# Operands of 8 and 16 rows widened to 72 and 128 rows in a decoder layer, with a new order of calls

## What was changed

The constants `selc` and `bsel` and the tiles `bpart`, `nm2` and `nmr` become taller or wider; what was added holds zeros, set by two fills on GpSimd and by the constants themselves. Besides this, the lists of calls of all engines and of the DMA issues are put in another order (a few lines of it are shown; the calls themselves stay the same).

```diff
+MROWS = 72
-        selc = sb("selc", [16, 8], BF16)
+        selc = sb("selc", [MROWS, 8], BF16)
-        bpart = sb("bpart", [8, D], F16)
-        bsel = sb("bsel", [8, 4], F16)
+        bpart = sb("bpart", [P, D], F16)
+        bsel = sb("bsel", [P, 4], F16)
-        nm2 = sb("nm2", [P, 2, 16], BF16)
-        nmr = sb("nmr", [16, 2, P], BF16)
+        nm2 = sb("nm2", [P, 2, MROWS], BF16)
+        nmr = sb("nmr", [MROWS, 2, P], BF16)
-        ps_m = ps_z[0:16, 0:64].bitcast(BF16)
+        ps_m = ps_z[0:MROWS, 0:64].bitcast(BF16)
 # GpSimd
+            def all_zeros():
+                prep.link(pool.memset(bpart[:], 0.0))
+                prep.link(pool.memset(nm2[:], 0.0))
+                assert prep.k == PG_ZERO
 # VectorE, bias_parts
+                dve.wait_ge(prep_g, PG_ZERO)
-                stt(bpart[:], bhigh, bm[:, 0:1], braw, ALU.mult, ALU.subtract).then_inc(bias_v, 1)
+                stt(bpart[0:8], bhigh, bm[:, 0:1], braw, ALU.mult, ALU.subtract).then_inc(bias_v, 1)
 # TensorE: proj_k, proj_v, proj_q, out_proj
-                mm(ps_k[t], bsel[:, 1:2].to_broadcast([8, P]), bpart[:], start=True, stop=False)
+                mm(ps_k[t], bsel[:, 1:2].to_broadcast([P, P]), bpart[:], start=True, stop=False)
-                    mm(o, bpart[:, f], bsel[:, 2:3].to_broadcast([8, S]), start=True, stop=False)
+                    mm(o, bpart[:, f], bsel[:, 2:3].to_broadcast([P, S]), start=True, stop=False)
-                mm(ps_q[b][t], bsel[:, 0:1].to_broadcast([8, P]), bpart[:], start=True, stop=False)
+                mm(ps_q[b][t], bsel[:, 0:1].to_broadcast([P, P]), bpart[:], start=True, stop=False)
-                mm(bank, bsel[:, 3:4].to_broadcast([8, P]), bpart[:], start=True, stop=False)
+                mm(bank, bsel[:, 3:4].to_broadcast([P, P]), bpart[:], start=True, stop=False)
 # TensorE: att_shifted
-                    mm(dst, selc[:, row:row + 1].to_broadcast([16, P]), nmr[:, u % 2], start=start, stop=False,
+                    mm(dst, selc[:, row:row + 1].to_broadcast([MROWS, P]), nmr[:, u % 2], start=start, stop=False,
 # SyncE, the order of the loads
             load_x(0)
-            load_window()
-            load_biases()
             load_x(1)
             stage(0)
+            load_biases()
+            stage(1)
+            load_window()
+            load_taps()
             load_ctx(0)
-            load_taps()
             load_masks()
-            stage(1)
+            stage(2)
             load_ctx(1)
-            stage(2)
             stage(3)
 # TensorE, a stretch of the new order
             traj_sums(1)
+            proj_k(0, 0)
+            proj_k(0, 1)
+            heads_k(0, 0, 0)
+            heads_k(0, 0, 1)
             traj_sum(0, 0)
             traj_sum(0, 1)
-            proj_k(0, 0)
-            proj_k(0, 1)
-            traj_window(1)
             proj_v(0)
 # constants
-    sel = np.concatenate([np.eye(8), np.eye(8)]).astype(np.float32)
-    bsel = -np.concatenate([np.eye(4), np.eye(4)]).astype(np.float16)
+    sel = np.concatenate([np.eye(8), np.eye(8), np.zeros((MROWS - 16, 8))]).astype(np.float32)
+    bsel = -np.concatenate([np.eye(4), np.eye(4), np.zeros((P - 8, 4))]).astype(np.float16)
```

More of the change, by code:

```diff
@@ L282, in decoder_layer @@
         PV_NORM, PV_GT = 3, 5
-        PG_LEN, PG_ONES, PG_IDENT = 4, 5, 6
+        PG_LEN, PG_ONES, PG_ZERO, PG_IDENT = 4, 5, 7, 8
         WV_SUM, WV_SCALE = 1, 3
@@ L362, in _ @@
             load_x(0)
-            load_window()
-            load_biases()
             load_x(1)
             stage(0)
+            load_biases()
+            stage(1)
+            load_window()
+            load_taps()
             load_ctx(0)
-            load_taps()
             load_masks()
-            stage(1)
+            stage(2)
             load_ctx(1)
-            stage(2)
             stage(3)
             stage(4)
+            stage(6)
             stage(5)
-            stage(6)
             stage(7)
             stage(8)
+            stage(9)
             stage(10)
-            stage(9)
             stage(11)
@@ L488, in _ @@
             all_ones()
+            all_zeros()
             lengths(0)
             lengths(1)
-            ctx_low(0)
+            unit_half()
             split_low(0)
@@ L494, in _ @@
             split_low(1)
+            ctx_low(0)
+            rstd_traj(0)
+            split_low(2)
+            weights(1)
             ctx_low(1)
[L496 to L499, removed]
             rstd_traj(1)
@@ L747, in _ @@
             guide_parts()
-            diff_high(0)
             squares(0)
             traj_tanh(0)
+            diff_high(0)
             squares(1)
-            bias_high()
-            diff_high(1)
+            own_high(0)
             traj_tanh(1)
             traj_exp(0)
-            ctx_high(0)
-            own_high(0)
+            diff_high(1)
             weights_high(0)
             split_high(0)
+            split_high(1)
             window_high(0)
+            bias_high()
+            ctx_high(0)
             traj_exp(1)
             own_high(1)
-            split_high(1)
             weights_high(1)
[L765 to L769, removed]
             proj_high("k", 0, 0)
             proj_high("k", 0, 1)
+            heads_even("k", 0, 0)
+            split_high(2)
+            heads_even("k", 0, 1)
+            ctx_high(1)
+            split_high(3)
+            traj_norm(0)
+            window_high(1)
+            proj_high("k", 1, 0)
+            proj_high("k", 1, 1)
+            heads_even("k", 1, 0)
             proj_high("x", 0, 0)
             proj_high("x", 0, 1)
[L774 to L777, removed]
             weight_mean(0)
-            heads_even("k", 1, 0)
-            proj_high("k", 1, 1)
             weight_mean(1)
             weight_mean(2)
-            weight_mean(3)
+            traj_norm(1)
             proj_high("q", 0, 0)
@@ L787, in _ @@
             heads_even("k", 1, 1)
+            att_rowmax(0)
             proj_high("x", 1, 0)
             heads_even("q", 0, 1)
-            att_rowmax(0)
-            proj_high("x", 1, 1)
+            weight_mean(3)
             att_exp(0, 0)
@@ L794, in _ @@
             att_exp(0, 2)
+            att_evict(0)
             att_rowmax(1)
-            att_evict(0)
+            proj_high("x", 1, 1)
+            att_rowmax(2)
+            att_high(0)
+            quantise(0)
+            quantise(1)
+            proj_high("q", 1, 0)
+            proj_high("q", 1, 1)
             att_exp(1, 0)
@@ L799, in _ @@
             att_exp(1, 2)
-            quantise(0)
-            quantise(1)
             quantise(2)
-            proj_high("q", 1, 0)
-            att_rowmax(2)
-            proj_high("q", 1, 1)
+            att_exp(2, 0)
+            heads_even("q", 1, 0)
             att_evict(1)
-            att_exp(2, 0)
-            att_high(0)
-            heads_even("q", 1, 0)
+            quantise(3)
+            att_rowmax(3)
             att_exp(2, 1)
@@ L812, in _ @@
             heads_even("q", 1, 1)
-            att_rowmax(3)
-            quantise(3)
-            att_high(1)
             att_exp(3, 0)
             att_exp(3, 1)
-            att_evict(2)
             att_exp(3, 2)
             weight_mean(4)
+            att_evict(2)
             att_evict(3)
+            att_high(1)
+            weight_mean(5)
+            att_high(2)
             att_rowmax(4)
-            att_high(2)
-            weight_mean(5)
             att_high(3)
@@ L829, in _ @@
             att_exp(4, 1)
+            att_exp(4, 2)
             mid_norm(0, 0)
             mid_norm(0, 1)
-            att_exp(4, 2)
-            quantise(4)
+            att_rowmax(5)
             att_evict(4)
-            att_rowmax(5)
-            x_ints(0)
             att_exp(5, 0)
             att_exp(5, 1)
-            att_rowmax(6)
-            att_high(4)
             att_exp(5, 2)
-            att_exp(6, 0)
+            x_ints(0)
             x_high(0)
             att_evict(5)
+            att_rowmax(6)
+            quantise(4)
+            att_rowmax(7)
+            x_transposed(0, 0)
+            x_transposed(0, 1)
+            att_exp(6, 0)
             att_exp(6, 1)
             att_exp(6, 2)
-            x_transposed(0, 0)
-            x_transposed(0, 1)
-            att_evict(6)
[L850 to L855, removed]
+            att_exp(7, 0)
+            quantise(5)
+            att_exp(7, 1)
+            att_exp(7, 2)
+            up_centre(0, 0)
+            att_high(4)
+            att_high(5)
+            att_evict(6)
+            att_evict(7)
             up_centre(0, 1)
-            att_high(5)
+            up_centre(0, 2)
             att_high(6)
-            att_evict(7)
-            up_centre(0, 2)
             att_high(7)
+            quantise(6)
+            quantise(7)
+            silu(0, 0)
             up_centre(0, 3)
[L863 to L866, removed]
             mid_norm(1, 0)
             mid_norm(1, 1)
-            up_centre(0, 5)
```

(250 more changed lines are left out.)

## What the kernel has to compute

```python
x = layernorm(x + trajectories(x, G))          # windows of 8 differences, softmax against G
q, k, v = x @ Wq.T + bq, ctx @ Wk.T + bk, ctx @ Wv.T + bv
q, k, v = (a.reshape(B, 16, S, 32) for a in (q, k, v))
s = where(causal, -inf, q @ k.T / sqrt(32))    # per head, 256 x 256
x = layernorm(x + reshape(softmax(s) @ v) @ Wp.T + bp)
h = bit_linear(x, w1)                          # 8-bit rows, weights -1, 0, 1; 512 -> 2048
h = silu(depthwise_conv1d(h, conv_w, conv_b))  # 3 taps along the sequence
x = layernorm(x + bit_linear(h, w2))           # 2048 -> 512
```

## Where the time went without the edit

| what | value |
|---|---|
| device time, median of 3 runs | 222.53 us (222.51 to 223.54) |
| profiled execution, its own time | 222.79 us |
| span of its slowest core (core 4) | 221.0 us |
| spans of the 8 cores | 217.8 to 221.0 us |
| PE (TensorE) busy | 185.1 us, 84% |
| DVE (VectorE) busy | 147.6 us, 67% |
| ACT (ScalarE) busy | 151.3 us, 68% |
| POOL (GpSimd) busy | 55.5 us, 25% |
| chain that ended last | PE 73%, DVE 13%, ACT 6%, DMA 4%, issue 2% |

### Profiler output for the unedited kernel

One profiled execution on the slowest core, in us unless ns is written; L12 is line 12 of the kernel. 1 busy time (PEld: TensorE's weight loads), 2 busy tenths in 40 slices (PEclk: granted clock), 3 DMA queues, 4 the chain that ended last, 5 costly groups with the idle time before them and its releaser, 6 DMA issues.

```text
span 221.0 us, 3978 instructions; the slowest of 8 cores (217.8 to 221.0 us)
## 1 busy us (share of the span) xinstructions
PE 185.1 (84%) x1530; PEld 120.8 (55%) x1530; DVE 147.6 (67%) x312; ACT 151.3 (68%) x215; POOL 55.5 (25%) x85
## 2 busy tenths in 40 slices
PE   0259298999999999999999889999959998469960
PEld 0237173475757486647554557784647997344420
DVE  0385868715721479286866857569799989993971
ACT  2463839851789275797896989958888584375652
POOL 0103296987460000001212110021300001703342
PEclk9999759999999999999999999999999999959995
DMA  5999952250504000057640000000000000000022
GB/s 114 276 338 271 307 182 90 102 190 3 193 9 184 0 0 3 0 186 221 218 141 0 4 0 3 4 0 3 0 0 0 3 1 0 0 3 0 0 95 95
DMA packets 9026, 17.89 MB, mean 81 GB/s; under 512 B 1064, under 2 KB 2600, under 8 KB 8496
## 3 DMA queue, kind: packets, MB, share of 16 engines
q1 hardware_dynamic: 9008, 17.65, 25.2%
HBM read 16.60 MB, written 1.05 MB: 80 GB/s over the span
## 4 chain that ended last, share of the span: by engine, by line
PE 73%; DVE 13%; ACT 6%; DMA 4%; issue 2%; SPq 1%; POOL 0%; DVEq 0%; POOLq 0%; ACTq 0%
PE ps_y L1442 5%; PE ps_f L1643 5%; DVE work L1133 4%; PE ps_o L1584 4%; DMA work<-in_xn 4%; PE ps_y L1541 3%; PE ps_x L1643 3%; PE ps_f L1669 3%; PE ps_x L1669 3%; PE ps_o L1424 2%; PE ps_x L1611 2%; PE ps_f L1463 2%; PE ps_z L1424 2%; PE ps_f L1611 2%; PE ps_f L1372 2%; PE ps_x L1372 2%
## 5 line engine op out<-in xcount | busy, mean ns | idle before, releaser
L441 POOL TENSOR_TENSOR parts<-oT,parts 128x256 f16<-128x256 f32 x8 | 6.1, 763 | 73.7 <-ACT parts L525 73.7
L1070 DVE TENSOR_REDUCE nmax<-ps_x 128x2 f32<-128x512 f32 (+1 forms) x24 | 15.9, 683 | 5.5 <-PE ps_x L1517 5.1
L395 POOL TENSOR_TENSOR sm<-sm,halves 128x1 f32<-128x1 f32 (+1 forms) x14 | 9.7, 696 | 32.7 <-DVE sm L948 23.2
L449 POOL TENSOR_TENSOR work<-work,on 128x1024 f32<-128x1024 f32 x3 | 8.1, 2707 | 38.7 <-ACT on L525 38.7
L1643 PE MATMUL ps_f<-ctxb,w 128*128 128x256 f16 x128 | 15.2, 273 | 2.9 <-DVE work L1133 2.9
L541 ACT ACTIVATE q8a<-rawb,wsc 128x2048 int8<-128x2048 f32 x8 | 15.7, 1990 | 0.2 <-DVE wsc L932 0.2
L1133 DVE SCALAR_TENSOR_TENSOR work<-ps_f,taps,work 128x255 f32<-128x255 f32 x32 | 13.8, 476 | 2.1 <-ACT work L700 1.8
L535 ACT ACTIVATE junk8a<-rawb 128x2048 int8<-128x2048 f32 x8 | 15.2, 1901 | 0.0
L1643 PEld LDWEIGHTS ps_f<-ctxb,w 128*128 128x128 fp8e4 x128 | 12.2, 98 | 5.3 <-DVE work L1133 3.4
L921 DVE TENSOR_SCALAR w<-q8a 128x2048 fp8e4<-128x2048 int8 x8 | 9.7, 1216 | 4.6 <-ACT q8a L541 4.5
L1442 PE MATMUL ps_y<-parts,wv 128*128 128x256 f16 x96 | 11.9, 273 | 0.0
(11 more groups left out here) (265 smaller groups left out, 498.5 us busy)
## 6 DMA issues: line engine op xcount, KB each, us to landing
rawb<-in_w1T SPq DMA_DIRECT2D x4, 1024.0 KB, 5.6
rawb<-in_w2T SPq DMA_DIRECT2D x4, 1024.0 KB, 6.9
xin<-in_x SPq DMA_DIRECT2D x2, 512.0 KB, 6.3
work<-in_xn SPq DMA_DIRECT2D x2, 512.0 KB, 8.1
rawb<-in_WkT SPq DMA_DIRECT2D x1, 1024.0 KB, 10.5
ctxb<-in_ctxT SPq DMA_DIRECT2D x2, 512.0 KB, 13.3
rawb<-in_WvT SPq DMA_DIRECT2D x1, 1024.0 KB, 11.3
rawb<-in_WqT SPq DMA_DIRECT2D x1, 1024.0 KB, 15.1
```

The costliest lines, as they stand in the source:

```text
L395: return tt(dst, src, halves[:, e * TT:e * TT + src.shape[1]], ALU.pow)
L1070: dve.tensor_reduce(dst, ps_x[:, (3 * u + s) % 2].rearrange("p (g k) -> p g k", g=heads), AX.X, ALU.max).then_inc(d_mx, 1)
```

## Measured

The kernel now needs 22.8% more time.

The changed kernel takes 274.03 us (median of 4 runs) where the kernel before takes 222.83 us on the same chip: a ratio of 1.228, 95% interval 1.223 to 1.234. It is slower by 51 us. The forecast was 215.5 us. The ratio leaves out one run of 289.9 us, in which the cores of one die were granted a lower clock. The profiled execution took 273.5 us, its slowest core (core 6) 271.7 us, and the other seven lie within 2.2 us of it.

A forecast was written before the change was run, and what follows sets the result against it. TensorE was taken to bound the kernel from near 38 to near 156 us; of 9.3 us removed there, 5 us up to 110 us and 2 us behind were expected: 222.5 - 7 = 215.5 us, range 212.5 to 219 us.

The forecast's parts named there:

- switches between few rows and full height: Value projection and attention on TensorE: about 0.19 us lost per projection period, 0.1 us on either side of an 8-row matmul.
- 72 rows count as tall: Attention on TensorE: 72 rows assumed to count as tall, as 96 do; going from 128 rows to 96 costs nothing.
- 9.3 us on TensorE and 7 us at the end: Bias and attention visits removed on TensorE: 20 x 0.19 + 24 x 0.23 = 9.3 us, of which 7 us reach the end.
- The loss per bank: Attention on TensorE: a bank takes 0.76 us, its 1,280 columns need 0.53 us, so 0.23 us is lost.
- 20 bias visits and 24 attention visits: Few-row visits on TensorE that the change removes, at most: 20 at 0.19 us and 24 at 0.23 us.
- Where the gain would lie: Up to 110 us, 5 of about 6 us; behind it, where ScalarE shares the limit, 2 of 3.5 us.
- The new order I count as zero.: Re-ordered calls and loads, whole kernel: no effect on the time, 0 us.
- The way to a slower end: Late constants or context hold TensorE back 5 us before 40 us, ScalarE swallows most attention gain: 224 us; chance slower 0.05.

## Afterwards

### Why the prediction was wrong

The changed kernel takes 274.0 us (ratio to before 1.228, 1.223 to 1.234) and not the 215.5 us forecast. The main cause is the new order of the calls. With the tall operands alone, in the old order, the kernel took 215.5 us (ratio 0.965); with the new order alone, and the short operands, it took 285.7 us (ratio 1.279).

- **That switches between few rows and full height cost TensorE about 0.1 us on either side, and that 72 rows count as tall.** Right. In the changed kernel a period of the value projection fell from 1.62 to 1.42 us and a bank of shifted scores from 0.76 to 0.56 us. The Trainium skill, page "TensorEngine Tiling (Array Packing)", section Key Properties, says that changing the tiling mode drains TensorE. A loss of about 0.1 us on either side fits this; the traces show the loss and not the mode.
- **That this is worth 9.3 us on TensorE and 7 us at the end.** Nearly right. The loss per bank was put at 0.23 us and measured 0.20 us: at 0.11 us for 256 columns, a bank's 1,280 columns need 0.55 us, not 0.53 us. The 20 bias visits and 24 attention visits then come to 8.8 us. Wide operands in the old order saved 7.3 us at the end (222.8 to 215.5 us).
- **Where the gain would lie: 5 us up to 110 us of the span, 2 us behind it.** Right. The product of scores that starts at 110.1 us in the kernel before starts at 105.3 us with wide operands alone, 4.8 us earlier; the other 2.5 us lie behind it.
- **"The new order I count as zero."** This is the step that failed: the term was 58.5 us (274.0 less 215.5). The prediction gave no reason for the zero. The calls do stay the same, but each of VectorE, ScalarE and GpSimd works through its list in order: where a call waits, all calls behind it wait too, ready or not. (The Trainium skill, page "Perfetto Trace Analysis", section Tensor Engine Instruction (MATMUL, LD_WEIGHTS), calls these engines strict FIFO; the trace agrees: in the changed kernel ScalarE's half of the second context needed only its load, and stood behind a copy for which ScalarE idled 10.4 us, and GpSimd's half stood behind an operation for which GpSimd idled 17.1 us.) The diff showed such moves, `bias_high` and `ctx_high(0)` (the splits of the bias and of a context) behind `window_high(0)`, `ctx_low(1)` behind `rstd_traj(0)`, `weight_scale(1)` behind `mid_scales(0)`, and the prediction names none of them.
- **The way to a slower end: loads of constants and context behind two megabytes of weights, 5 us.** The side was right, the cause and the size were not. No long wait of TensorE ends with a load, but with VectorE, GpSimd or ScalarE, and these three waited for loads 4.0 us in all, 5.0 us in the kernel before. The order of the loads alone was not tried.

Where the 58.5 us lie: with the old order up to the first call of attention and the new one behind it the kernel took 245.8 us (30.3 us lost), the other way round 244.2 us (28.7 us lost), and the two sum to the whole. Part of it was traced to single calls. Moving six calls (the splits of the two contexts and of the bias) forward gave 6.8 us of the 28.7 us back; moving VectorE's `weight_scale(1)` (a scale of the feed-forward weights) one place forward, ahead of `mid_scales(0)` (the scales behind attention's layer norm), gave 5.8 us of the 30.3 us back: it reads out the bank into which TensorE's next `att_maxT` (the turning of the row maxima) writes. The other 46 us were not taken apart; the traces show more waits of the same kind there, such as 4.6 us of `att_maxT` waiting for VectorE's `att_norm` in three pieces, but these were only read and not tested.

Such a wait cost more than its length, for the granted clock fell too. In the changed kernel TensorE idled 6.0 us ahead of a key projection and then ran it at a granted clock of 0.50 (1.2 GHz): 5.33 us where the next, equal one took 2.75 us. With `weight_scale(1)` moved, the wait shrank by 2.6 us, the clock behind it was 1.00 and not 0.50, and the kernel was 5.8 us faster. In all of attention the changed kernel had a mean clock of 0.84 (1.00 before) and TensorE idled 20 us longer. It was busy 73.1 us there, and 59.0 us with the same wide operands in the old order: 14 us more for the same work.

### What to carry to other kernels

A re-ordering of the lists is a change of its own, and the first thing to price: for each call moved back, look at what it now stands behind, what that waits for, and who needs the moved call. A tuned order leaves little slack (TensorE idled 1.5 us of 66 in attention before), so an added wait of a few microseconds shows at the end, and the fallen clock adds to it. And where a narrow operand stands between full-height ones, fill it with zero rows: it cost two small fills and saved 3.5% here (ratio 0.965).

### What the runs showed of the hardware

- A matmul of 8 or 16 rows between matmuls of 96 or 128 rows costs about 0.2 us more than its columns, 0.1 us on the way in and 0.1 us on the way out (a period of the value projection took 1.62 us, and 1.42 us with 128 rows); four of 16 rows following each other pay once (a bank of shifted scores took 0.76 us, and 0.56 us with 72 rows). At 72 rows nothing is lost to a neighbour of 96 or 128 rows (the next start came 0.22 us after four matmuls of 128 columns).
- The granted clock after a wait: after 6.0 us of idle TensorE worked 5 us at 0.50; after 3.9 us of idle the 16 matmuls behind it took 1.51 us, in a stretch at 0.50; after 1.3 us at the same place they took 0.86 us, at 1.00.
- The length of the wait alone does not say what it costs. The same key projection, 2.75 us at full clock, took 4.02 us after 6.2 us of idle in the changed kernel, and 4.92 us after 4.8 us of idle where six calls had been moved.
